# Dealing a partial sort by rank at level 8, and 782 gathers without a loop

### What is the reference?

```python
h = norm * (xn @ W.T + bias)                        # norm = rsqrt(1 + degree)
agg = segment_sum(h[cols], rows, num_segments=n)    # rows = src, cols = dst, 100000 edges
x = x + norm * (agg + h) + attention(xn)
x = x + ffn(layernorm(x))                           # only the 3124 nodes of largest weight
```

### Which lines change?

Levels 1 to 8 run as before on 768 columns, but the levels that fit into 32 columns take the left-over columns along. The last exchange of level 8 deals the ranks of each run of 256 into the hands, and three small operations place the left-over columns; levels 9 and 10 ahead of the deal are gone, and behind it the merge begins at runs of 64 (levels 7 to 10) instead of 256 (levels 9 and 10). The two key buffers change places. The gathers were a loop of 23 rounds that read their indices from a small buffer, filled by SyncE's queue in four parts per round; now all 782 are written out, and each reads its column of the sorted indices itself.

```diff
-            with at_head(nc.sync, 0, NROUND - 1) as i:
-                for part, (lo, hi) in enumerate(IDX_PARTS):
-                    for k in range(lo, hi):
-                        landed(i, k)
-                    indices(i + 1, part)
+                for k in range(ROUND):
+                    landed(i, k)
...
-            with at_head(nc.gpsimd, 0, NROUND) as i:
-                for part, (lo, hi) in enumerate(IDX_PARTS):
-
-                    g.wait_ge(s_idx[part], i * 16 + 16)
-                    for k in range(lo, hi):
-                        if k == ROUND - 6 // GROUP:
-                            g.wait_ge(s["vdone"], 1)
-
-                        g.wait_ge(s["freed"], i * ROUND + (k + 1))
-                        g.sem_inc(s["issued"], 1)
-                        for j in range(k * GROUP, (k + 1) * GROUP):
-                            g.indirect_dma_start(
-                                out=gath[:, j, :], out_offset=None, in_=table[:, :],
-                                in_offset=bass.IndirectOffsetOnAxis(ap=idx_stage[:, j:j + 1],
-                                                                    axis=0)).then_inc(s_slot[j], 16)
+            for n in range(NBLK):
+                if n == ROUND - 6 // GROUP:
+                    g.wait_ge(s["vdone"], 1)
+                if n * GROUP == FIRST_LANES * LANES:
+                    g.wait_ge(s["tabs"], 2)
+                g.wait_ge(s["freed"], n + 1)
+                g.sem_inc(s["issued"], 1)
+                for t in range(n * GROUP, (n + 1) * GROUP):
+                    g.indirect_dma_start(
+                        out=gath[:, t % NB, :], out_offset=None, in_=table[:, :],
+                        in_offset=bass.IndirectOffsetOnAxis(ap=col_of[:, t:t + 1], axis=0)).then_inc(s_slot[t % NB], 16)
...
-            step(nc.vector.memset(keyA[:, :], EMPTY))
...
-            step(nc.vector.tensor_scalar(keyA[:, 0:EARLY], keyA[:, 0:EARLY], sign[:, 0:1], None, ALU.mult))
+            step(nc.vector.tensor_scalar(keyA[:, 0:EC], keyA[:, 0:EC], sign[:, 0:1], None, ALU.mult))
+
+            def early_stage(k, e, open_keys=True):
+
+                local_stage(k, e, 0, EC if 1 << k <= EC - EARLY else EARLY, open_keys)
+
...
-            for k, e in early[LEADS[4]:]:
-                local_stage(k, e, 0, EARLY)
-
-            step(nc.vector.tensor_scalar(keyA[:, EARLY:COLS], keyA[:, EARLY:COLS], sign[:, 0:1], None, ALU.mult))
-            few = [(k, e) for k, e in early if 1 << k <= EC - EARLY]
-            assert len(few) % 2 == 1 and cur[0] is keyA
-            for k, e in few:
-                local_stage(k, e, EARLY, EC, open_keys=False)
-            tail = COLS - (EC - EARLY)
-            step(nc.vector.tensor_tensor(keyA[:, EARLY:EC], keyB[:, EARLY:EC], keyA[:, tail:COLS], ALU.min))
-            step(nc.vector.tensor_tensor(keyA[:, tail:COLS], keyB[:, EARLY:EC], keyA[:, tail:COLS], ALU.max))
-            cur.reverse()
-            upper = local[len(early):]
-            for k, e in upper[:-1]:
-                local_stage(k, e, 0, COLS)
-            a, b = cur
-            by_four = a[:, :].rearrange("p (r h two) -> p h two r", h=2, two=2)
-            by_hand = b[:, :].rearrange("p (h two r) -> p h two r", h=2, two=2)
-            exchange(by_four[:, :, 0, :], by_four[:, :, 1, :], by_hand[:, :, 0, :], by_hand[:, :, 1, :])
+            step(nc.vector.memset(keyB[:, EC:COLS], EMPTY))
+            step(nc.vector.tensor_scalar(keyB[:, EC:COLS], keyB[:, EC:COLS], sign[:, 0:1], None, ALU.mult))
+            for k, e in early[LEADS[4]:-1]:
+                early_stage(k, e)
+            hand_main, spare = EARLY // GROUPS, (EC - EARLY) // GROUPS
+            by_four = keyB[:, 0:EARLY].rearrange("p (r h two) -> p h two r", h=2, two=2)
+            by_hand = keyA[:, :].rearrange("p (h two r) -> p h two r", h=2, two=2)
+            lasts = keyB[:, EARLY:COLS].rearrange("p (r c) -> p c r", c=GROUPS)
+            to = keyA[:, :].rearrange("p (c r) -> p c r", c=GROUPS)
+            nc.vector.tensor_tensor(to[:, :, hand_main:hand_main + spare], lasts[:, :, 0:spare],
+                                    lasts[:, :, HAND - hand_main - spare:], ALU.min).then_inc(s["chain"], 1)
+            nc.vector.tensor_tensor(to[:, :, HAND - spare:], lasts[:, :, 0:spare],
+                                    lasts[:, :, HAND - hand_main - spare:], ALU.max).then_inc(s["chain"], 1)
+            nc.vector.tensor_copy(to[:, :, hand_main + spare:HAND - spare],
+                                  lasts[:, :, spare:HAND - hand_main - spare]).then_inc(s["chain"], 1)
+            made[0] += 3
+            exchange(by_four[:, :, 0, :], by_four[:, :, 1, :], by_hand[:, :, 0, 0:hand_main], by_hand[:, :, 1, 0:hand_main], 3)
+            upper = [(k, e) for k, e in local if 1 << k > HAND // 4]
```

More of the change, by code:

```diff
@@ L65 @@
 SEARCH = sum(STEPS)
-IDX_PARTS = ((0, 4), (4, 8), (8, 12), (12, ROUND))
 NB_KT = 2
@@ L121, in gps_layer @@
         gath_g = gath[:, :, :].rearrange("p (g u) c -> p g (u c)", u=GROUP)
-        idx_stage = sb("idx_stage", [128, NB], I32)
         tile_keys = keyB
-        ranked_keys, dealt_keys = keyB, keyA
+        ranked_keys, dealt_keys = keyA, keyB
         tiles_below = tile_keys[:, 800:800 + 2 * (NW - 1)].rearrange("p (a w) -> p a w", a=2)
@@ L259, in gps_layer @@
         s_tab = [sem(f"s_tab{j}") for j in range(NPARTS)]
-        s_idx = [sem(f"s_idx{j}") for j in range(len(IDX_PARTS))]
         s_x = [sem(f"s_in{j}") for j in range(NXL)]
@@ L360, in _ @@
             sp.sem_inc(s["freed"], ROUND - LAG)
[L362 to L365, removed]
             def landed(i, k):
@@ L373, in landed @@
                 sp.sem_inc(s["freed"], 1)
-            for part in range(len(IDX_PARTS)):
-                indices(0, part)
             sp.wait_ge(s["due"], 1)
@@ L1076, in _ @@
             early = [(k, e) for k, e in local if k <= EARLY_LOG]
-            step(nc.vector.tensor_scalar(keyA[:, 0:EARLY], keyA[:, 0:EARLY], sign[:, 0:1], None, ALU.mult))
+            step(nc.vector.tensor_scalar(keyA[:, 0:EC], keyA[:, 0:EC], sign[:, 0:1], None, ALU.mult))
+            def early_stage(k, e, open_keys=True):
+                local_stage(k, e, 0, EC if 1 << k <= EC - EARLY else EARLY, open_keys)
             def lead(lo, hi):
                 for k, e in early[lo:hi]:
-                    local_stage(k, e, 0, EARLY, open_keys=False)
+                    early_stage(k, e, open_keys=False)
             lead(0, LEADS[0])
@@ L1147, in _ @@
-            exchange(by_four[:, :, 0, :], by_four[:, :, 1, :], by_hand[:, :, 0, :], by_hand[:, :, 1, :])
+            step(nc.vector.memset(keyB[:, EC:COLS], EMPTY))
+            step(nc.vector.tensor_scalar(keyB[:, EC:COLS], keyB[:, EC:COLS], sign[:, 0:1], None, ALU.mult))
+            for k, e in early[LEADS[4]:-1]:
+                early_stage(k, e)
+            assert len([k for k, e in early if 1 << k <= EC - EARLY]) % 2 == 1 and cur[0] is keyB
+            hand_main, spare = EARLY // GROUPS, (EC - EARLY) // GROUPS
```

### What does the profiler show before the change?

The page is one execution under the profiler, slowest core; times in us unless marked ns, Lnnn a source line. Parts: engine busy times, 40 slices in busy tenths (PEclk is TensorE's granted clock), DMA queues, the critical chain, the costliest instruction groups (busy, mean ns, idle before and its releaser), DMA issues.

```text
span 1413.5 us, 30287 instructions
## 1 busy us (share of the span) xinstructions
PE 1115.4 (79%) x6477; PEld 813.7 (58%) x6478; DVE 994.6 (70%) x3592; ACT 372.9 (26%) x1168; POOL 800.8 (57%) x851
## 2 busy tenths in 40 slices
PE   0488998999958888888888887888877788788853
PEld 0488886788825555555555555556555555555533
DVE  7998998899556666666666665665665665666667
ACT  5844464665501111111111111111111111111100
POOL 0000001441767777777777777777777777777710
PEclk9689999999979999999999999999999998999975
DMA  9100211332434444444444434444444443444305
GB/s 234 24 2 2 93 67 32 89 106 81 149 112 120 118 113 118 119 118 118 119 120 118 119 111 118 117 119 119 113 118 118 119 119 111 119 119 119 112 26 181
DMA packets 89628, 150.13 MB, mean 106 GB/s; under 512 B 31231, under 2 KB 61663, under 8 KB 88955
## 3 DMA queue, kind: packets, MB, share of 16 engines
q0 software_dynamic: 37536, 102.55, 25.3%
q1 hardware_dynamic: 30438, 25.96, 6.8%
q10 hardware_dynamic: 21606, 21.05, 5.0%
HBM read 132.83 MB, written 12.80 MB: 103 GB/s over the span
## 4 chain that ended last, share of the span: by engine, by line
PE 35%; DVE 26%; issue 14%; POOL 12%; DMA 6%; SPq 2%; DVEq 2%; ACT 1%; POOLq 0%; ACTq 0%
POOL gath L441 12%; PE bank L820 10%; PE bank L865 6%; PE bank L875 5%; DVE big_t L988 4%; DMA gath<-table,idx_stage 4%; DVE onehot L1268 3%; PE bank L758 3%; PE bank L750 3%; PE bank L742 2%; DVE gath L983 2%; PE bank L835 1%; PE bank L647 1%; DVE big_g L1461 1%; SPq L371 1%
## 5 line engine op out<-in xcount | busy, mean ns | idle before, releaser
L441 POOL DMA_INDIRECT gath<-table,idx_stage x782 | 752.1, 962 | 270.3 <-issue 223.1
L820 PE MATMUL bank<-gath,onehot 128*128 x916 | 297.6, 426 | 109.9 <-SPq L370 56.6
L1268 DVE TENSOR_SCALAR onehot<-iota_b,row_of,minus_row 128x128 bf16 x916 | 253.9, 328 | 102.1 <-issue 74.1
L820 PEld LDWEIGHTS bank<-gath,onehot 128*128 x916 | 89.0, 97 | 315.1 <-DVE onehot L1268 149.6
L865 PE MATMUL bank<-vv,w_sb 128*128 128x125 f32 x1600 | 204.0, 289 | 0.9 <-ACT vv L605 0.9
L619 ACT ACTIVATE WT<-bank,norm 125x256 f32<-125x256 f32 x50 | 23.7, 473 | 665.7 <-PE bank L827 653.2
L865 PEld LDWEIGHTS bank<-vv,w_sb 128*128 128x128 f32 x1600 | 197.3, 205 | 1.8 <-ACT vv L605 1.7
L875 PE MATMUL bank<-w_sb,keyB 128*125 128x256 f32 x800 | 181.0, 380 | 0.0
L425 POOL TENSOR_TENSOR parts<-h_s,parts 125x256 f16<-125x256 f32 x50 | 43.7, 880 | 234.3 <-ACT parts L550 234.1
L1298 DVE SCALAR_TENSOR_TENSOR WT<-bank,norm,WT 125x256 f32<-125x256 f32 x50 | 24.2, 484 | 199.3 <-ACT WT L619 191.7
L875 PEld LDWEIGHTS bank<-w_sb,keyB 128*125 128x125 f32 x800 | 146.4, 188 | 19.6
(11 more groups left out here) (294 smaller groups left out, 1529.7 us busy)
## 6 DMA issues: line engine op xcount, KB each, us to landing
gath<-table,idx_stage POOLq DMA_INDIRECT x782, 2.8
onehot<-in_x ACTq DMA_DIRECT2D x50, 125.0 KB
parts<-table ACTq DMA_DIRECT2D x50, 125.0 KB
h_s<-in_x ACTq DMA_DIRECT2D x50, 125.0 KB
big_g<-in_x SPq DMA_DIRECT2D x5, 1120.0 KB
table<-parts SPq DMA_DIRECT2D x50, 112.0 KB
out<-big_g SPq DMA_DIRECT2D x8, 560.0 KB
w_sb<-in_L_ffn_w SPq DMA_DIRECT2D x2, 1024.0 KB
```

The source lines that it names most:

```text
L441: g.indirect_dma_start(out=gath[:, j, :], out_offset=None, in_=table[:, :], in_offset=bass.IndirectOffsetOnAxis(ap=idx_stage[:, j:j + 1], ...
L820: last = t.matmul(bank[0][:, 0:PART], onehot_g[:, hot_slots, u * 128:(u + 1) * 128].rearrange("p a r -> p (a r)"), gath_g[:, slots, u * PA ...
L1268: last = nc.vector.tensor_scalar(onehot_g[:, slots, u * 128:(u + 1) * 128].rearrange("p a r -> p (a r)"), iota_b[:, :], row_of[:, bass.ds( ...
```

### How fast was the old version?

| what | value |
|---|---|
| time, median of 3 | 1414.61 us (1414.58 to 1415.68) |
| the profiled execution's own time, its span | 1415.22 us, 1413.5 us |
| busy over the span: TensorE, VectorE, GpSimd, ScalarE | 1115.4, 994.6, 800.8, 372.9 us |
| the exchange that deals: start of its second half, duration | 201.81 us, 1.01 us |
| VectorE idle before `kmax`'s row is split (line 995), for ScalarE | 7.7 us |
| VectorE idle before line 1210, for TensorE's count at line 778 | 16.5 us |
| TensorE busy in 250 to 400 us | 143.0 us |
| GpSimd busy in 400 to 1200 us, instructions | 605.1 us, x635 |
| matmuls of the visits (line 820), two for each visit | x916 |

### Faster or slower?

Run time stayed within half a per cent, up by 0.15%.

The changed kernel takes 1416.63 us (1413.54 to 1419.54), the kernel before in the same series 1414.60 us: a ratio of 1.0015, with a 95% interval of 1.0008 to 1.0023. It is about 2 us slower, a loss of 0.15% that the interval keeps apart from nothing. The profiled execution took 1416.85 us, its span is 1415.1 us.

The account below looks back on a forecast made before the run. VectorE's sort until about 395 us, then the 782 gathers to 1349 us, were taken to bound the kernel. +10 (later second pass) - 4 (gathers written out) + 2 (more visits) = +8 us: 1422 us, range 1406 to 1432.

Parts of the forecast that it names:

- the band within 0.2%: Whole kernel: time within 0.2% of the kernel before, chance 0.14; faster had 0.24, slower 0.62.
- The deal becomes ready near 164 us but lands near 185, behind the weight loads.: Sort and its queue: deal ready near 164 us instead of 202.8, landing near 185 instead of 208.5, 23.5 us earlier.
- the forecast's other side: If the deal overtakes the weight loads, landing near 172 us: second pass 2.5 us earlier, gathers 8 us less, end 1405 us.
- The last maximum comes about 10 us later, and the second pass with it.: Behind the deal: 19 more exchanges (29.3 us), six more reductions (4.1 us); TensorE's second pass starts about 10 us later.
- the 1.54 us: VectorE's sort: price taken for each full-width exchange; 19 more of them behind the deal made 29.3 us.
- The second pass starts when the last maximum is there.: Until about 395 us: VectorE's sort, with the key maxima TensorE's first pass awaits, sets when the second pass can start.
- The later second pass delays the end by as much.: Gathers: their ring waits for the second pass's end, so they start later with it; +10 us in the sum.
- Writing the gathers out saves 4 us.: Gathers: writing them out saves at most the 0.02 us above 1.25 us each; 4 us likely.
- More visits cost 2 us.: Windows: dealing by shorter runs balances them less well; 2 us allowed for more visits.

### Why was the prediction off?

Forecast were 1422 us and a loss of 0.5% through a later second pass; measured were 1416.63 us, a loss of 0.15% (1.0008 to 1.0023 as a ratio). The direction was right; the loss lies in the band within 0.2% that the forecast had given a chance of 0.14.

The main cause of the outcome is a longer stretch without a maximum. TensorE's first pass makes the attention keys of two windows at a time (a pair) and may be only two pairs ahead of VectorE's maxima of those keys, which VectorE takes after a fixed count of its sort's exchanges. In the changed kernel the dealt keys land only behind the weight loads of their queue, and VectorE, idle for 6.7 us until then, does nine full exchanges before the next maximum: 19.4 us lie between two maxima there (176.84 to 196.20 us), where the longest stretch of the kernel before is 11.2 us. So the first pass stands still for 9.8 us at 187 to 197 us (the kernel before: 4.0 us in two waits), its clock falls to 1.2 GHz meanwhile, and its last pair comes 3.5 us later. With the maxima behind the deal taken six exchanges sooner, and nothing else changed, that wait was 1.6 us, the last pair came at 228.43 instead of 236.56 us, and the kernel took 1407.65 us.

- *The deal becomes ready near 164 us but lands near 185, behind the weight loads.* Right where it counts: it was ready at 169.3 us, 5 us later than forecast, issued at 175.0 us behind the loads, and landed at 184.2. With the weight loads put behind the deal, it landed at 181.3 us and the kernel took 1413.88 us; the landing near 172 us of the forecast's other side was not reached even so, since other transfers still go ahead.
- *The last maximum comes about 10 us later, and the second pass with it.* This is the step that failed: the direction was right, the size about three times too large, and the link wrong. The second pass came 3.5 us later and the last maximum 4.3. Two terms of the sum were mis-sized. A full exchange takes 1.33 us from start to start where GpSimd is idle (two halves of 0.69 us that overlap slightly); the 1.54 us were a mean over a stretch in which GpSimd works beside VectorE for part of the time. Nineteen exchanges are 25 us, not 29. And the kernel before did not go on when its deal had landed, at 208.5 us, but at 210.96 us, when other work of VectorE was done; so the merge now starts 26.7 us earlier, not 23.5. The two together take 7 us off the forecast.
- *The second pass starts when the last maximum is there.* In neither kernel. Its feature windows start right behind the first pass, at 240.17 us (236.63 before), ahead of the last maximum at 246.28 us (241.99). Its attention part needs a row made of the maxima, for which VectorE waits 7.0 us (7.7 before) until ScalarE is through with eight feature windows. With a maximum after every 11 quarters of an exchange instead of 12, the last one came 2.5 us sooner and the kernel still took 1417.71 us. That the last maximum and the first pass moved by nearly the same, 4.3 and 3.5 us, is luck.
- *The later second pass delays the end by as much.* Only in part. The gathers do not hang on its end alone: the twenty-ninth, the first that takes one of the second pass's slots, starts 2.6 us after the table of visits, from which SyncE reads when a slot is free again, has landed, in both kernels, and that landed 1.5 us later. The second pass ended 3.9 us later, but the table's transfer took 1.85 instead of 3.74 us, 6 us after GpSimd's last gather had been issued; in the kernel before gathers were still running. That the idle queues made it shorter is argued, not shown. Behind the first window 1.7 us were left, at the closing combination 2.3.
- *Writing the gathers out saves 4 us.* It saves nothing that can be measured: alone it took 1413.74 us, a ratio of 0.9997 (0.9985 to 1.0008). The gathers follow each other at 1.25 us in a loop or not, and the 0.02 us above it were not the loop's: written out, they took 1.28 us each over all. Without this term the forecast would have been 1426 us; the saving that did not come hid part of the error in the second pass, which is luck too.
- *More visits cost 2 us.* There are five more (926 matmuls instead of 916), and the stage of the gathers takes as long as before, 985.9 us against 985.2, where single executions differ by 4 us.

### What carries over to other kernels?

When one engine releases another at fixed counts of its own work, moving a long wait or a burst of other work changes when each release comes; look for the longest stretch without a release (here 19.4 us against 11.2), not for the last one. A transfer that becomes ready sooner gains nothing beyond the point where what stands ahead of it in its queue is done: here the dealt keys were ready 33.5 us sooner, but the merge that needs them started only 26.7 us sooner. And take the price of an instruction from a stretch in which the same neighbours run, not from a mean over the whole stage.

### What was not expected of the hardware?

An idle stretch can cost TensorE more than its length, and by how much differs between executions. In the changed kernel one pair of keys ran at 1.2 GHz after a wait of 9.8 us (3.70 instead of 1.91 us); with the new deal but the old loop of gathers, after the same wait, two did, and that first pass took 82.2 us from the pair that starts near 158 us to its last pair instead of 78.3. A wait of 5.2 us brought two slow pairs as well, one of 4.6 us, in the kernel before with only the gathers written out, brought one. A wait of 1.05 us in the kernel before was followed by a slow pair (3.32 us), and a wait of 1.04 us at the same place with only the gathers written out by none (1.95 us).

VectorE's exchanges slow down at times beside GpSimd: half an exchange takes 0.69 us alone and 1.04 to 1.19 us at 242.9 to 246.2 us, where GpSimd subtracts the first feature parts (242.86 to 244.61 and 245.03 to 245.70 us). It is not always VectorE that loses: in the kernel before, a half at 241.27 us kept its 0.68 us, and the subtraction that began beside it at 241.48 us took 1.00 instead of 0.67 us. That the two engines hold each other up is read from these times; no run was made for it.
